# A fused cross-attention and mixture-of-experts block: three weight cuts moved to GpSimd, cuts re-ordered on VectorE, and tile offsets read one by one on SyncE

## The chip, the core and the metric

The kernel runs on one core of one Trainium2 chip. The metric is device time in microseconds (us): 231.2 us for the kernel before, the median of three runs (230.69, 231.2, 231.97).

## The reference

The block works on 2 x 1024 tokens of width 256, in float32. First a gated cross-attention with a context of 77 rows, then a gated feed-forward of two parts: a shared one, and a mixture of 8 experts with the two best of each token.

```python
x = x + tanh(g_xattn) * xattn(layernorm(x), ctx, mask, W, b)
h = layernorm(x)
logits = h @ w_router; top_logits, top_idx = top_k(logits, 2); scores = softmax(top_logits)
moe    = sum over the two chosen experts e: scores * (silu(proj) * gate @ fc2_w[e]),  proj, gate = split(h @ fc1_w[e])
shared = silu(h @ gate_w) * (h @ up_w) @ down_w
x = x + tanh(g_ffn) * (moe + shared)
```

## The kernel before

Every large product is done in three matmuls: an operand is cut into a high part (`hi`, written by ScalarE) and the rest (`lo`, raw minus high), and hi x hi, hi x lo and lo x hi are added up in PSUM. So each of the 30 weight chunks (128 x 512 floats) is loaded by SyncE's queue, cut high by ScalarE (`cut_hi`), and cut low by GpSimd or VectorE (`cut_lo`, L248). `by_pool` (L243) says whose a chunk is: the first 7 and the five of `MID` are GpSimd's, the other 18 VectorE's.

The order of work on each engine is written out by hand; semaphores connect the engines, and an engine takes its instructions strictly in order. The stages are:

1. Attention and second layernorm, in 8 groups of 256 tokens. Into them are woven the router, and then the ranks of the tokens in their experts.
2. The shared feed-forward, in 16 units `n` (four blocks of 512 tokens times four blocks of the inner width). Unit `n` is `gate` and `up` on TensorE, `silu` and `silu_hi` on ScalarE, `product(n)` and `product_lo(n)` on VectorE, `down(n)` on TensorE. TensorE's `gate` of unit n waits until product n-2 has freed its banks (`after(pe, "prod", n - 1)`); then it weaves `down(n-2)` into the `up` of unit n. Two units, `U0` = 14 and 15, are kept back for the very end.
3. Meanwhile, GpSimd scatters the 2048 tokens' rows to the DRAM table `rows` with 32 indirect DMAs (L406), each expert having a region of its own; `MID`'s cuts stand between them. SyncE writes rows of padding behind each region (L279 to L281), the number of rows read from `cnti` by a `value_load` for each of 8 experts.
4. VectorE computes from the counts which expert each of `N_TILES` = 39 tiles of 128 rows belongs to, and where it begins: `t_off` (L936 to L939), between products 7 and 8. SyncE reads the 39 values of `t_off` into registers (L285 to L289), waits for the scatters (`scattered`, L290), and then issues for each tile a transposing DMA of its rows (`xt`, L295) and a small one of its fields (`xinfo`, L296); eight tiles are in flight.
5. The expert tiles: `m_up(t)` (three-way product with `fc1`), SiLU and product, `m_turn_a`, `m_down(t)`, and GpSimd's scatter of the result to `parts` (L446). ScalarE's `m_x(t)` cuts the tile's rows high as soon as the DMA has landed, VectorE's `m_x(t)` cuts them low, and `m_up(t)` waits for that.
6. At the end the two kept-back units, the sums of `parts`, and the output.

Around the change: `cut_later(u)` (L825) does VectorE's cuts that belong behind product u, as many as `LATER[u]` says. From u = 8 on the first of them stood ahead of `product_lo(u)` and the others behind it. Ahead of the first `m_up`, TensorE waits for all 30 cuts (L1307, L1308) and then issues, in this order, `m_up(0)`, `down(13)`, `m_up(1)`, `m_turn_a(0)`, `m_up(2)`.

Of the kernel before, what the change touches and what calls it, by code (L numbers as in the profile page):

```python
# [32 lines left out]
PAD_ROW = E * REGION  # L33
ROW = D + 8
F0, F1, F2, F3 = (D // 2 + i for i in range(4))
N_TILES = (2 * TOK + E * (P - 1)) // P
# [5 lines left out]
CHUNKS = SCH + WCH  # L42
# [5 lines left out]
IN_A = 7  # L48
HELD = 2
U0 = UNITS - HELD  # L50
MID = tuple(IN_A + 2 * i for i in range(5))
LATER = {3: 1, 4: 1, 5: 1, 6: 1, 7: 2, 8: 2, 9: 2, 10: 3, 11: 3, 12: 2}
ORDER = list(range(SCH + 8)) + list(range(SCH + 12, CHUNKS)) + list(range(SCH + 8, SCH + 12))


def build(nc, x, ctx_t, ctx_in, mask, small, W_t, chunks, out):
# [7 lines left out]
    with ExitStack() as ctx:  # L64
# [5 lines left out]
        def sb(name, shape, dt=F32):  # L70
            n = 1
            for d in shape[1:]:
                n *= d
            n *= 2 if dt in (BF16, U16) else 1 if dt is U8 else 4
            h = at_byte(name, shape, dt, here[0])
            here[0] += (n + 31) // 32 * 32
            return h
# [113 lines left out]
        t_off = sb("t_off", [P, N_TILES], I32)  # L191
# [29 lines left out]
        def after(eng, name, value):  # L221
            if not (isinstance(value, int) and value <= 0):
                eng.wait_ge(s[name], value)  # L223
# [13 lines left out]
        def chunk_bufs(i):  # L237
            c = ORDER[i]
            raw_, hi_, lo_ = (sw_raw, sw_hi, sw_lo) if c < SCH else (ew_raw, ew_hi, ew_lo)
            c = c if c < SCH else c - SCH  # L240
            return raw_[:, c, :], hi_[:, c, :], lo_[:, c, :]

        def by_pool(i):  # L243
            return i < IN_A or i in MID

        def chunks_at(slot_):
            return 1 if 1 <= slot_ <= IN_A else 0
# [1 line left out]
        def cut_lo(eng, i):  # L249
            after(eng, "chunk_h", i + 1)  # L250
            raw_, hi_, lo_ = chunk_bufs(i)
            eng.tensor_tensor(out=lo_, in0=raw_, in1=hi_.bitcast(F32), op=ALU.subtract)\
                .then_inc(s["chunk_lp" if by_pool(i) else "chunk_lv"], 1)
# [3 lines left out]
        @block.sync  # L257
        def _(sp):
            def load_x(g):
                b, t = g // (NG // B), GT * (g % (NG // B))  # L260
                sp.dma_start(acc[:, GT * g:GT * g + GT, :], x_v[b, :, t:t + GT, :]).then_inc(x_in[g], 16)

            sp.dma_start(acc[0:P // 2, 0:GT, :], x_v[0, 0:P // 2, 0:GT, :]).then_inc(x_in[0], 16)
            load_x(1)
            sp.dma_start(sm[:], small).then_inc(small_in, 16)
            sp.dma_start(mrow[:], mask).then_inc(mask_in, 16)
            sp.wait_ge(x_in[0], 32)
            for g in range(2, NG):
                load_x(g)

            for i in range(0, CHUNKS, 2):
                c = ORDER[i]
                to = sw_raw[:, c:c + 2, :] if c < SCH else ew_raw[:, c - SCH:c - SCH + 2, :]
                sp.dma_start(to, chunks[c:c + 2].rearrange("c p n -> p c n")).then_inc(chunk_in[i // 2], 16)

            after(sp, "const_r", 7)
            sp.dma_start(rows[PAD_ROW:PAD_ROW + P, :], pad_rows[:].bitcast(U16)).then_inc(s["pads"], 16)
            after(sp, "tb", 2)
            for e in range(E):  # L279
                c = sp.value_load(cnti[0:1, 0, e:e + 1], min_val=0, max_val=TOK)  # L280
                sp.dma_start(rows[bass.ds(c + e * REGION, P), :], pad_rows[:].bitcast(U16)).then_inc(s["pads"], 16)  # L281
            after(sp, "pads", 16 * (E + 1))
            after(sp, "tiles_known", 3)

            off = []  # L285
            for t in range(0, N_TILES, 8):
                off += nc.values_load_multi_w_load_instructions(
                    t_off[0:1, t:min(t + 8, N_TILES)], engines=(mybir.EngineType.SP,), min_val=0, max_val=2 * PAD_ROW,
                    skip_runtime_bounds_check_because="t_off is a row of the table or PAD_ROW, by construction")[1]  # L289
            after(sp, "scattered", 16 * 2 * NT)  # L290
            for t in range(N_TILES):
                i = t % LOADS
                after(sp, "xT_l", t - LOADS + 1)
                after(sp, "w_f", t - LOADS + 1)
                sp.dma_start_transpose(xt[:, i].bitcast(U16), halves[bass.ds(off[t], 2 * P), 0:D]).then_inc(tile_in[i], 16)  # L295
                sp.dma_start(xinfo[:, i, :], halves[bass.ds(off[t], 2 * P), D:ROW].bitcast(F32)  # L296
                             .rearrange("(p h) f -> p h f", h=2)[:, 0, :])\
                    .then_inc(info_in[i], 16)

            for part, landed, buf in ((0, low_in, low_buf), (1, high_in, high_buf)):  # L300
                least = (TOK if part == 0 else 2 * TOK) // P // SLOTS
                n = [sp.value_load(turns_n[0:1, part, p:p + 1], min_val=16 * least, max_val=16 * N_TILES)
                     for p in range(SLOTS)]
                for p in range(SLOTS):
                    sp.wait_ge(part_out[p], n[p])
                for g in range(NS):
                    if g >= 2:
                        sp.wait_ge(landed[g - 2], 16)
                    sp.dma_start(buf[:, ST * g:ST * g + ST, :], parts_v[part, g])\
                        .then_inc(landed[g], 16)  # L310
            for g in range(NS - 1):
                after(sp, "done", g + 1)
                b, t = g // (NS // B), ST * (g % (NS // B))
                sp.dma_start(out_v[b, :, t:t + ST, :], acc[:, ST * g:ST * g + ST, :]).then_inc(s["outs"], 16)
            after(sp, "dn_added", TOK // P)
            sp.dma_start(out_v[B - 1, :, TB - 2:TB, :], acc[:, NT - 2:NT, :]).then_inc(s["outs"], 16)
            for p in range(SLOTS):
                sp.wait_ge(part_out[p], 16 * ((N_TILES + SLOTS - 1 - p) // SLOTS))
            after(sp, "outs", 16 * (NS + 1))

        @block.gpsimd
        def _(pool):
# [74 lines left out]
            def scatter(h, n0, n1):  # L397
                if n0 == 0:
                    after(pool, "fields", 2 * (h + 1))
                    after(pool, "low_expert", h + 1)  # L400
                    after(pool, "const_r", 7)
                    after(pool, "slots", h + 1)
                for n in range(n0, n1):
                    k, i = n % 2, n // 2
                    after(pool, "h_planes", 2 * ((HT * h + i) // GT + 1))
                    pool.indirect_dma_start(  # L406
                        out=rows, out_offset=bass.IndirectOffsetOnAxis(ap=slot[:, h, k, i:i + 1], axis=0),
                        in_=hwords[:, HT * h + i, :], in_offset=None, bounds_check=PAD_ROW - 1, oob_is_err=False,
                    ).then_inc(s["scattered"], 16)
# [30 lines left out]
            scatter(1, 6, 11)  # L440
            cut_lo(pool, MID[4])
            scatter(1, 11, 2 * HT)
            for t in range(N_TILES):
                after(pool, "dst_f", t + 1)
                after(pool, "y_sb", t + 1)
                pool.indirect_dma_start(  # L446
                    out=parts, out_offset=bass.IndirectOffsetOnAxis(ap=dst[:, t:t + 1], axis=0),
                    in_=y_out[:, t % SLOTS, :], in_offset=None, bounds_check=2 * TOK - 1, oob_is_err=False,
                ).then_inc(part_out[t % SLOTS], 16)
# [211 lines left out]
        def _(v):  # L661
# [160 lines left out]
                then(v.tensor_reduce(slotf[:], q[:], X, ALU.add))  # L822
                v.tensor_copy(slot[:, h], slotf[:]).then_inc(s["slots"], 1)

            def cut_later(u, some=slice(None)):  # L825
                mine = [i for i in range(IN_A, CHUNKS) if i not in MID]
                first = sum(m for w, m in LATER.items() if w < u)
                for i in mine[first:first + LATER.get(u, 0)][some]:
                    cut_lo(v, i)
                    after(v, "chunk_lv", mine.index(i) + 1)  # L830

# [58 lines left out]
            second_choice(1)  # L890
            product_lo(3)
            cut_later(3)
            weigh(1)
            product(4)
# [45 lines left out]
            for u in range(8, U0 - 1):  # L940
                product(u)
                if u % FC == 1:
                    add_down(u // FC - 1)
                cut_later(u, slice(0, 1))
                product_lo(u)
                cut_later(u, slice(1, None))

            def m_x(t, p):
                after(v, "xT_h", t + 1)
# [70 lines left out]
        def _(pe):  # L1020
# [283 lines left out]
            gate_up(U0 - 1)  # L1304
            down(U0 - 3)
            down(U0 - 2)
            after(pe, "chunk_lp", IN_A + len(MID))  # L1307
            after(pe, "chunk_lv", CHUNKS - IN_A - len(MID))  # L1308
            after(pe, "sil", U0)
            after(pe, "tiles_known", 3)  # L1310
            e = [expert_of(0)]
# [61 lines left out]
```

## Time and profile before

| | |
|---|---|
| median of three runs | 231.2 us |
| the profiled execution's own time | 231.2 us |
| its span | 229.5 us |
| TensorE matmul, busy | 215.0 us (94%) |
| VectorE busy | 167.8 us (73%) |
| ScalarE busy | 134.0 us (58%) |
| GpSimd busy | 120.1 us (52%) |

The span is the profiled execution from its first to its last instruction; 1.7 us of the time lie around it. PE is TensorE, PEld its weight loads, DVE VectorE, ACT ScalarE, POOL GpSimd, SP SyncE, and a q behind an engine's name means its sequencer, which issues DMAs and reads registers and is not counted as busy. A busy TensorE says that its matmuls follow one another, not at which clock they ran.

### The profile page before, as it was taken

How to read it: one execution, taken by the hardware profiler on the slowest of the kernel's cores; microseconds unless marked ns; L12 is line 12 of the kernel's file. 1: busy time of each engine (PE TensorE's matmuls, PEld its weight loads, DVE VectorE, ACT ScalarE, POOL GpSimd, SP SyncE). 2: the span in 40 equal slices, each digit the busy share in tenths (PEclk: the TensorE clock that was granted, in tenths of full speed). 3: DMA queues.
4: the chain of work that ended last, by engine and by line, in shares of the span. 5: the costliest groups of instructions: out<-in, count | busy, mean ns of one | idle time of the engine just before them, and what ended most of it. 6: DMA issues, size and time to landing. Idle time of an engine off the chain costs nothing.

```text
span 229.5 us, 5076 instructions
## 1 busy us (share of the span) xinstructions
PE 215.0 (94%) x1347; PEld 186.4 (81%) x1347; DVE 167.8 (73%) x516; ACT 134.0 (58%) x332; POOL 120.1 (52%) x175
## 2 busy tenths in 40 slices
PE   7788999999989999969999999999999999999984
PEld 7577899987788788858878888888888888887863
DVE  1978787797756699999966775666666575755794
ACT  2475788888877863344543565656565655655330
POOL 1688889562776887878400244434353434344600
PEclk9999999999999999979999999999999999999999
DMA  5899960000112223522223465545645555308887
GB/s 147 278 389 407 402 251 3 0 0 3 47 72 74 94 71 128 205 96 94 74 46 71 93 104 130 120 115 115 121 107 138 118 102 119 88 33 295 270 269 309
DMA packets 39346, 32.12 MB, mean 140 GB/s; under 512 B 29254, under 2 KB 30539, under 8 KB 39320
## 3 DMA queue, kind: packets, MB, share of 16 engines
q1 hardware_dynamic: 35312, 22.31, 33.9%
q0 software_dynamic: 3408, 8.53, 11.4%
q10 hardware_dynamic: 600, 0.97, 1.3%
q8 instruction: 12, 0.20, 0.4%
q14 instruction: 14, 0.11, 0.2%
HBM read 14.84 MB, written 12.75 MB: 120 GB/s over the span
## 4 chain that ended last, share of the span: by engine, by line
PE 51%; DVE 3%; issue 2%; ACT 1%; DVEq 0%; ACTq 0%
PE bank L1030 40%; PE bank L1293 4%; PE bank L1166 2%; PE bank L1180 2%; PE bank L1187 2%; DVE act_lo L665 1%; DVE acc L745 1%; ACT act_hi L459 0%; PE bank L1215 0%; DVE act L965 0%; DVE acc L1002 0%; ACT act L616 0%; DVE m_xt_lo L665 0%; DVEq L64 0%; DVEq L223 0%
## 5 line engine op out<-in xcount | busy, mean ns | idle before, releaser
L446 POOL DMA_INDIRECT parts<-y_out,dst x39 | 38.8, 996 | 66.8 <-DVE dst L959 46.4
L406 POOL DMA_INDIRECT rows<-hwords,slot x32 | 33.4, 1042 | 12.3 <-issue 10.7
L965 DVE TENSOR_TENSOR act<-act,bank 128x256 f32<-128x256 f32 x39 | 16.4, 422 | 30.4 <-issue 19.1
L616 ACT ACTIVATE act<-bank 128x256 f32<-128x256 f32 x39 | 15.0, 385 | 38.0 <-PE bank L1030 38.0
L1030 PE MATMUL bank<-ew_hi,m_xt_hi 128*128 x78 | 31.3, 401 | 0.6 <-DVE m_xt_lo L665 0.6
L1030 PE MATMUL bank<-ew_hi,m_xt_lo 128*128 x78 | 30.9, 397 | 0.0
L1030 PE MATMUL bank<-ew_lo,m_xt_hi 128*128 x78 | 30.8, 395 | 0.0
L1030 PE MATMUL bank<-ew_hi,act_hi 128*128 x78 | 25.2, 322 | 0.2 <-DVE act_lo L665 0.2
L459 ACT ACTIVATE act_hi<-act 128x512 fp32r<-128x512 f32 x16 | 10.1, 630 | 24.3 <-DVE act L725 14.8
L1030 PE MATMUL bank<-ew_lo,act_hi 128*128 x78 | 21.9, 281 | 0.0
L1030 PE MATMUL bank<-ew_hi,act_lo 128*128 x78 | 21.9, 281 | 0.0
L628 ACT ACTIVATE y_out<-bank,w_t 128x256 f32<-128x256 f32 x39 | 18.5, 475 | 1.7 <-PE bank L1030 1.1
L1030 PEld LDWEIGHTS bank<-ew_hi,m_xt_lo 128*128 128x128 f32 x78 | 14.7, 188 | 3.7
L665 DVE TENSOR_TENSOR act_lo<-bank,act_hi 128x256 fp32r<-128x256 f32 x39 | 16.3, 418 | 1.0 <-ACT act_hi L459 1.0
L1030 PEld LDWEIGHTS bank<-ew_hi,m_xt_hi 128*128 128x128 f32 x78 | 14.8, 190 | 2.8 <-issue 0.8
L459 ACT ACTIVATE m_xt_hi<-xt 128x256 fp32r<-128x256 f32 x39 | 16.4, 420 | 0.6 <-DMA xt<-rows 0.6
L665 DVE TENSOR_TENSOR m_xt_lo<-xt,m_xt_hi 128x256 fp32r<-128x256 f32 x39 | 16.2, 416 | 0.3 <-ACT m_xt_hi L459 0.3
L1030 PEld LDWEIGHTS bank<-ew_lo,m_xt_hi 128*128 128x128 f32 x78 | 14.7, 188 | 1.7
L1293 PEld LDWEIGHTS bank<-ident,act 128*128 128x128 f32 x78 | 10.8, 139 | 5.9 <-issue 0.6
L1293 PE MATMUL bank<-ident,act 128*128 128x128 f32 x78 | 14.9, 273 | 0.4 <-DVE act_lo L665 0.4
L1030 PEld LDWEIGHTS bank<-ew_hi,act_hi 128*128 128x128 f32 x78 | 14.9, 191 | 0.5 <-issue 0.4
L459 ACT ACTIVATE act_hi<-bank 128x256 fp32r<-128x256 f32 x39 | 14.8, 379 | 0.4 <-PE bank L1293 0.4
(186 smaller groups left out, 639.8 us busy)
## 6 DMA issues: line engine op xcount, KB each, us to landing
ew_raw<-in_chunks SPq DMA_DIRECT2D x12, 512.0 KB, 11.1
low_buf<-parts SPq DMA_DIRECT2D x4, 512.0 KB
high_buf<-parts SPq DMA_DIRECT2D x4, 512.0 KB, 4.3
acc<-in_x SPq DMA_DIRECT2D x7, 256.0 KB, 5.1
sw_raw<-in_chunks SPq DMA_DIRECT2D x3, 512.0 KB, 8.3
out<-acc SPq DMA_DIRECT2D x3, 512.0 KB, 2.8
rows<-pad_rows SPq DMA_DIRECT2D x9, 132.0 KB
xt<-rows SPq DMA_TRANSPOSE x39
```

Source lines behind the costliest of these rows:

```text
L406: pool.indirect_dma_start(out=rows, out_offset=bass.IndirectOffsetOnAxis(ap=slot[:, h, k, i:i + 1], axis=0), in_=hwords[:, HT * h + i, :], ...
L446: pool.indirect_dma_start(out=parts, out_offset=bass.IndirectOffsetOnAxis(ap=dst[:, t:t + 1], axis=0), in_=y_out[:, t % SLOTS, :], in_offs ...
L459: return a.activation(out_, in_, ACT.Identity).then_inc(s[name], 1)
L616: a.activation(act[:, p, 0:I], M_H[p][:, 0:I], ACT.Silu).then_inc(s["m_sil"], 1)
L628: a.activation(y_out[:, t % SLOTS, :], M_Y[p][:, 0:D], ACT.Identity, scale=w_t[:, t:t + 1])\
L665: return TT(out_, in_, hi_.bitcast(F32), ALU.subtract).then_inc(s[name], 1)
L965: TT(act[:, p, 0:I], act[:, p, 0:I], M_H[p][:, I:2 * I], ALU.mult).then_inc(s["m_prod"], 1)
L1030: ins = pe.matmul(ps, a, b, start=first and i == 0, stop=last and i == total - 1, skip_group_check=not lone)
L1166: ins = pe.matmul(gate_to[:], x_[:, k, fs], y_[:, k, gs], start=i == 0, stop=i == len(rest) - 1, skip_group_check=True)
L1180: ins = pe.matmul(up_to[:], x_[:, 2 + k, fs], y_[:, k, gs], start=i == 0, stop=i == len(rest) - 1, skip_group_check=True)
L1187: ins = pe.matmul(BD[e][j // 2][:, (j % 2) * D:(j % 2) * D + D], a_[:, m % 2, j * P:j * P + P], w_[:, 4 + b // 2, (b % 2) * D:(b % 2) * D ...
L1293: ins = pe.transpose(M_A[:, k * P:(k + 1) * P], act[:, p, k * P:(k + 1) * P], ident[:])
```

## The change

Three things are edited.

- The chunks of the last three places in the order of loading (`LAST`, places 27 to 29; the weights of expert 3) are cut low by GpSimd, in a row behind its last scatter of rows, and no longer by VectorE. TensorE's two waits count accordingly.
- `LATER` is redistributed over the units (15 cuts and not 18; one and not two behind product 7), and from unit 8 on all cuts of a unit stand ahead of its `product_lo`.
- SyncE reads each of the 39 tile offsets with a `value_load` of its own, with bounds, and not eight at a time with the check of bounds left out.

```diff
-LATER = {3: 1, 4: 1, 5: 1, 6: 1, 7: 2, 8: 2, 9: 2, 10: 3, 11: 3, 12: 2}
+LAST = tuple(range(CHUNKS - 3, CHUNKS))
+LATER = {3: 1, 4: 1, 5: 1, 6: 1, 7: 1, 8: 1, 9: 2, 10: 2, 11: 2, 12: 3}
...
         def by_pool(i):
-            return i < IN_A or i in MID
+            return i < IN_A or i in MID + LAST
...
-            off = []
-            for t in range(0, N_TILES, 8):
-                off += nc.values_load_multi_w_load_instructions(
-                    t_off[0:1, t:min(t + 8, N_TILES)], engines=(mybir.EngineType.SP,), min_val=0, max_val=2 * PAD_ROW,
-                    skip_runtime_bounds_check_because="t_off is a row of the table or PAD_ROW, by construction")[1]
+            off = [sp.value_load(t_off[0:1, t:t + 1], min_val=0, max_val=2 * PAD_ROW) for t in range(N_TILES)]
             after(sp, "scattered", 16 * 2 * NT)
...
             scatter(1, 11, 2 * HT)
+            for i in LAST:
+                cut_lo(pool, i)
             for t in range(N_TILES):
                 after(pool, "dst_f", t + 1)
...
                 if u % FC == 1:
                     add_down(u // FC - 1)
-                cut_later(u, slice(0, 1))
+                cut_later(u)
                 product_lo(u)
-                cut_later(u, slice(1, None))
...
-            after(pe, "chunk_lp", IN_A + len(MID))
-            after(pe, "chunk_lv", CHUNKS - IN_A - len(MID))
+            after(pe, "chunk_lp", IN_A + len(MID + LAST))
+            after(pe, "chunk_lv", CHUNKS - IN_A - len(MID + LAST))
```

## Rows read from the trace of the kernel before

**Rows 1.** The page's part 1: busy time and share of the span.
```profile
PE 215.0 (94%) x1347; PEld 186.4 (81%) x1347; DVE 167.8 (73%) x516; ACT 134.0 (58%) x332; POOL 120.1 (52%) x175
```

**Rows 2.** Chain of waits around the first expert tile: start, us, what.
```profile
114.40 4.19 PE bank L1030 x24
...
118.68 0.64 ACT act_hi L459
...
119.34 0.69 DVE act_lo L665
120.04 0.35 DVE m_xt_lo L665
120.38 0.14 issue
120.52 4.43 PE bank L1030 x24
```

**Rows 3.** Windows: stretch, length, busy by engine, granted clock, DMA share, GB/s.
```profile
89.60:93.82 4.22, 4.22 (x27) 3.69 (x26) 3.81 (x13) 1.65 (x4) 3.31 (x3) 1.00 0.58 198
...
98.00:99.96 1.96, 0.17 (x2) 0.03 (x1) 1.89 (x5) 0.11 (x1) 1.66 (x2) 1.00 0.40 142
99.96:105.83 5.87, 5.87 (x25) 5.04 (x26) 5.68 (x9) 4.20 (x8) 4.77 (x6) 0.71 0.25 92
...
120.52:208.40 87.88, 87.88 (x525) 75.47 (x525) 58.01 (x232) 50.87 (x146) 33.14 (x35) 1.00 0.49 106
```

**Rows 4.** Waits of SyncE's queue, 95 to 121 us: total, times, longest.
```profile
SPq L295 <- DMA rows<-hwords,slot: 11.6, 1, 11.6
SPq L223 <- DVE t_off L939: 1.1, 1, 1.1
SPq L287 <- DMA rows<-pad_rows: 0.5, 1, 0.5
```

**Rows 5.** SyncE's register reads by line: ns min/median/max, first and last start.
```profile
L287 SPq TENSOR_LOAD <-t_off x5: 526/744/1182, 99.8 to 102.5; - x5
...
L280 SPq TENSOR_LOAD <-cnti x8: 10/193/469, 86.9 to 97.0; - x8
...
L302 SPq TENSOR_LOAD <-turns_n x4: 262/266/269, 198.0 to 199.6; - x4
L302 SPq FUSED_REGOPS  x4: 147/158/345, 198.3 to 199.9; - x4
L302 SPq SEQ_ASSERT  x4: 15/18/24, 198.5 to 200.3; - x4
...
L302 SPq TENSOR_LOAD <-turns_n x4: 262/264/283, 211.4 to 213.4; - x4
```

**Rows 6.** Timeline of SyncE's queue: the first tiles' transposing DMAs, start and us.
```profile
115.37 1.32 SPq L295 DMA_TRANSPOSE xt<-rows  x1
...
117.47 1.22 SPq L295 DMA_TRANSPOSE xt<-rows  x1
```

**Rows 7.** Timelines of ScalarE and of VectorE: the second tile's two cuts.
```profile
120.23 0.42 ACT L459 ACTIVATE m_xt_hi<-xt 128x256 fp32r<-128x256 f32 x1 [0.61 <-DMA xt<-rows]
...
120.68 0.43 DVE L665 TENSOR_TENSOR m_xt_lo<-xt,m_xt_hi 128x256 fp32r<-128x256 f32 x1 [0.31 <-ACT m_xt_hi L459]
```

**Rows 8.** The low cuts of the experts' weights by engine, and the comparison for t_off (VectorE's timeline).
```profile
L252 DVE TENSOR_TENSOR ew_lo<-ew_raw,ew_hi x18: 677/684/1800, 76.0 to 116.4; 128x512 fp32r<-128x512 f32 x18
...
L252 POOL TENSOR_TENSOR ew_lo<-ew_raw,ew_hi x6: 1286/1303/1312, 49.8 to 104.0; 128x512 fp32r<-128x512 f32 x6
...
95.96 1.87 DVE L936 TENSOR_TENSOR cmp<-e,t_exp 128x351 f32<-128x351 f32 x1
```

**Rows 9.** GpSimd's first scatter of results in its timeline, with the idle time before it.
```profile
128.86 0.97 POOL L446 DMA_INDIRECT parts<-y_out,dst  x1 [16.75 <-ACT y_out L628]
```

**Rows 10.** Timelines: VectorE's product_lo(12), and TensorE's first matmul of down(12).
```profile
115.81 0.69 DVE L665 TENSOR_TENSOR act_lo<-act,act_hi 128x512 fp32r<-128x512 f32 x1 [0.15 <-DVE ew_lo L252]
...
118.42 0.28 PE L1030 MATMUL bank<-sw_hi,act_hi 128*128 128x256 f32 x1
```

More of the change, by code:

```diff
@@ L823, in slots, with cut_later @@
                 v.tensor_copy(slot[:, h], slotf[:]).then_inc(s["slots"], 1)
-            def cut_later(u, some=slice(None)):
-                mine = [i for i in range(IN_A, CHUNKS) if i not in MID]
+            def cut_later(u):
+                mine = [i for i in range(IN_A, CHUNKS) if i not in MID + LAST]
                 first = sum(m for w, m in LATER.items() if w < u)
-                for i in mine[first:first + LATER.get(u, 0)][some]:
+                for i in mine[first:first + LATER.get(u, 0)]:
                     cut_lo(v, i)
```

## The prediction

> **What bounds the kernel now.** I read four views in this order. The page's busy times first [rows 1]: TensorE is busy for 215.0 of 229.5 us, so a change that touches no matmul can only fill or widen the few holes in TensorE's work. Then the windows [rows 3], to find those holes near the edits. In 98.00 to 99.96 us TensorE works for 0.17 us; in the unit after that the mean granted clock is 0.71, against 1.00 in the unit from 89.60 on. From 120.52 to 208.40 TensorE has not a moment's pause (87.88 of 87.88 us). So whatever shifts the first matmul of the expert stage shifts the end by the same amount. Third, the chain of waits [rows 2]: it runs through the last shared matmuls, then ScalarE's act_hi, VectorE's act_lo and the first tile's m_xt_lo, and reaches the first expert matmul, m_up(0), at 120.52. The tile's rows themselves were there in time. Last, SyncE's queue [rows 4], since it is what brings them: it waited 0.5 us for the rows of padding before the first read of t_off, which starts at 99.8 [rows 5], and 11.6 us for the scatters before the first tile's DMA at 115.37 [rows 6]. That 11.6 us is the only cover that the reading of the offsets has. The point to keep in mind is that it is measured on a queue that is in no busy table.
>
> **The offsets, part by part.** Removed: five reads of eight values each, the first starting at 99.8 and the last at 102.5 [rows 5]. Added: 39 single reads with bounds. The trace has this same call twice in other places, for `cnti` and for `turns_n`. There each value is three instructions, one after the other: a TENSOR_LOAD (median 266 ns), a FUSED_REGOPS (158 ns) and a SEQ_ASSERT (18 ns) [rows 5]; the reads in groups of eight have no such companions. Four calls in a row start from 198.0 to 199.6, so 1.6/3 = 0.53 us apart; the other four from 211.4 to 213.4, 0.67 us apart. The mean is 0.60. Between the reads of `cnti` lie DMAs too, so their spacing of (97.0 - 86.9)/7 = 1.44 us is only a far upper bound. The far lower bound is the read in groups, 744/8 = 0.09 us a value.
>
> 39 x 0.60 = 23.4 us. The start does not move: the padding rows released it, and not t_off, although that comes earlier. 99.8 + 23.4 = 123.2 us, where the scatters had let SyncE go at 115.3. The cover of 11.6 us is used up and 8 us are late. With 0.53 it is 120.5, with 0.67 it is 125.9. To stay hidden a value would have to take (115.3 - 99.8)/39 = 0.40 us.
>
> From there to TensorE: the first transposing DMA starts 0.1 us later, at 123.3. The second tile shows the way that follows with nothing but its DMA to wait for: issued at 117.47 [rows 6], its high cut starts at 120.23 (2.76 us), the low cut 0.45 us later and takes 0.43 us [rows 7], and from there TensorE takes 0.14 us [rows 2]. In sum 3.78 us, so m_up(0) starts at 127.1, which is 6.6 us after 120.52. By the other two spacings it is 124.4 (+3.9) and 129.8 (+9.3). The tiles then come 117.47 - 115.37 = 2.1 us apart, and TensorE takes 2.34 us for one (525 matmuls in 87.88 us, 14 to a tile [rows 3]), so the later ones are in time and the shift is paid once. VectorE has four additions and product 1 queued behind the third tile's cut, which also comes late; I estimate 0.3 us of waiting from that, within the slower clock below.
>
> **The clock.** In the trace TensorE stood still for 1.8 us until 99.96, and then the granted clock fell to a mean of 0.71 over one unit, 5.87 us instead of 4.22 [rows 3]: 1.65 us lost, with the clock at the lower of its two levels, 1.2 GHz, for a part of the stretch. The new pause is longer, from about 120 (or earlier) to 127. I expect the lower level to be granted again and put 1.65 us for it; the bounds are nothing, and twice that.
>
> The page "TensorE: Matmul & The Clock Gate" of the Trainium skill (section "What's actually happening") says that the clock falls back to 1.2 GHz after an idle stretch and returns after a busy one; the trace agrees as far as the fall behind the 1.8 us pause, and by the rule the long pause would be followed by a slow stretch again, as taken.
>
> **The cuts.** VectorE loses three cuts of 0.684 us and GpSimd gains three of 1.303 us [rows 8]. One of VectorE's stood between product 7 and the computation of t_off, whose first comparison took 1.87 us at 95.96 [rows 8]; the cuts' median of 684 and maximum of 1800 ns show the same stretching. Both stretched operations stand beside a GpSimd cut. With 0.7 us less ahead of it, the comparison may escape as well. So product 8, which ended TensorE's pause at 99.96, comes 0.7 to 2 us earlier; the pause shrinks or closes and the slow clock behind it (1.65 us) may go. It is worth 0.7 to 3.4 us at unit 10, and nothing at the end, because m_up(0) now waits for a DMA whose time hangs on 99.8 and the reads alone. The same waiting swallows what the new order costs. In unit 12 two more cuts stand ahead of product_lo(12), which ran at 115.81 where down(12) needed it at 118.42 [rows 10]: 2 x 0.68 = 1.4 us, and up to 1.1 us for each of two collisions with GpSimd's new cuts, so it ends between 117.9 and 120.1, before 127. GpSimd was idle for 16.75 us up to 128.86 [rows 9], and 3 x 1.303 = 3.9 us fit in: its cuts end at about 116.
>
> The page "SBUF — State Buffer" of the Trainium skill (section "SBUF: two separate sides") says that a VectorE operation with two SBUF inputs and a GpSimd operation that reads SBUF exclude each other for a whole instruction. The stretched rows agree (1.87 and 1.80 us), and by the rule each of the three new GpSimd cuts can hold up one operation of VectorE.
>
> **The sum.** 6.6 + 1.65 = 8.25 us on the profiled execution's own 231.2 (a span of 229.5 and 1.7 around it; the median is 231.2 too): 239.4 us.
>
> **The rivals.** (a) The reads are late, but the clock stays up: 231.2 + 6.6 = 237.8. For it speaks that the 0.58 us pause at 119.9 left no mark in the windows; against it, that 1.8 us did. (b) The reads take longer still, as their neighbours' stretching would allow (the grouped reads range from 526 to 1182 ns, a factor above two): at 0.75 us a value they end at 129.1, m_up(0) starts at 132.9, and the time is 231.2 + 12.4 + 1.65 = 245.3.
>
> The page "DMA: Bandwidth & Descriptors" (section "Latency and other measured facts") of the Trainium skill gives about 600 ns as the floor of a tensor_load. The trace has 266 ns, so the measurement decides against it; with 0.6 us and the check's 0.28 us a value, an estimate by that page would be 39 x 0.88 = 34 us and a time near 251.
>
> (c) The other side, and at once the case in which the change does not do what it says: the reads stay hidden, since the checks are dropped or run beside the next load. The load alone is 0.27 us, 39 of them 10.5 us, ended at 110.3, before the scatters. From the point of 0.40 us a value downwards this decides. Then the gain at unit 10 counts, until the first tile's DMA stops it: 115.37 + 3.78 = 119.15 against 120.52, at most 1.4 us, so 229.8 to 230.5. Against it: in both groups of four the next load starts only after the assert. (d) The reads are hidden, but the cuts of unit 12 hold up product_lo(12) until 120.1. Product 13, the high and low parts and the tile's cut follow (0.75 + 0.64 + 0.69 + 0.43), m_up(0) at 122.8 at worst: 231.2 to 233.5.
>
> **How the numbers follow.** Reads late with a slow clock 0.74, (a) 0.09, (b) with the page's variant 0.07, (c) 0.06, (d) 0.04. The likeliest gives 239.4. The range takes in both bounds of spacing and clock: 231.2 + 3.9 = 235.1, and 231.2 + 9.3 + 3.3 = 243.8; (a) lies inside, and (b) to (d), less than 2 in 10, outside. No change here means within 0.5%, about what a measurement of this kernel can tell: 230.0 to 232.4. Slower is the first three and half of (d), 0.92; half of (c) and half of (d) fall within the band, 0.05; faster 0.03.
>
> **What would show it.** On SyncE's queue: 39 TENSOR_LOADs on the line of the offsets, 0.53 to 0.67 us apart, with as many SEQ_ASSERTs; its wait for the scatters gone; the first DMA_TRANSPOSE at about 123. ScalarE's first m_xt_hi waiting some 6 us for DMA xt<-rows, m_up(0) at about 127 with clock near 0.5 behind it, and the pause before unit 10 shorter. The forecast is wrong if no assert appears or the last read ends before 115.3. If the reads are as said and the time is not, the fault lies in the clock or in what follows m_up(0).

## The result, and the profile after

The changed kernel takes 240.25 us (median of four runs, 238.93 to 242.0) against 231.58 us in the same comparison: 1.038 of the time before, with a 95% interval of 1.031 to 1.046. The forecast was 239.4 us, in a range of 235.1 to 243.8. The execution that was profiled took 240.49 us and has a span of 238.8 us, 9.3 us more than the span before.

The views follow in the order of the argument. First the page's busy times; they answer to [rows 1].

```profile
PE 216.5 (91%) x1347; PEld 187.2 (78%) x1347; DVE 168.6 (71%) x513; ACT 134.2 (56%) x332; POOL 124.4 (52%) x178
```

TensorE's sum of busy time has grown by 1.5 us though its instructions are the same in number: some of them ran slower. The other 7.8 us of the span are idle. GpSimd has three instructions more and VectorE three fewer.

SyncE's reads of the offsets by line, with shortest, median and longest duration in ns and the first and last start; and its queue's first two issues for tiles, in the timeline. They answer to [rows 5] and [rows 6].

```profile
L286 SPq TENSOR_LOAD <-t_off x39: 14/267/506, 100.7 to 122.5; - x39
L286 SPq FUSED_REGOPS  x39: 6/147/454, 101.0 to 122.8; - x39
L286 SPq SEQ_ASSERT  x39: 3/18/18, 101.3 to 123.0; - x39
...
123.17 1.31 SPq L292 DMA_TRANSPOSE xt<-rows  x1
124.75 0.39 SPq L293 DMA_DIRECT2D xinfo<-rows  x1
```

There are 39 loads with 39 checks, and (122.5 - 100.7)/38 = 0.57 us from one load to the next. The first tile's DMA is issued right behind the last check, at 123.17 and not at 115.37. The line for the wait on the scatters, 11.6 us in [rows 4], has disappeared from the queue's waits: the scatters had long landed.

The waits of ScalarE, VectorE and TensorE between 95 and 135 us: who waited for whom, total, times, longest.

```profile
ACT m_xt_hi L458 <- DMA xt<-rows: 8.6, 3, 5.6
...
DVE m_xt_lo L664 <- ACT m_xt_hi L458: 8.3, 3, 5.4
PE bank L1028 <- DVE m_xt_lo L664: 6.3, 1, 6.3
```

One late DMA, seen three times: ScalarE waits 5.6 us for the first tile, VectorE for ScalarE, TensorE for VectorE. These are not three losses; only TensorE's 6.3 us counts.

Windows of the changed kernel: stretch, length, then each engine's busy time, granted clock, share of the DMA engines, GB/s. They answer to [rows 3].

```profile
97.85:98.97 1.12, 0.00 (x1) 0.04 (x1) 1.09 (x4) 0.12 (x1) 0.82 (x2) 1.00 0.45 158
...
120.66:126.93 6.27, 0.00 (x2) 0.01 (x1) 0.75 (x2) 0.42 (x1) 0.00 (x0) 0.74 0.14 28
126.93:130.44 3.51, 3.51 (x10) 2.93 (x11) 0.92 (x5) 0.80 (x2) 0.00 (x0) 0.50 0.37 69
...
126.93:234.43 107.50, 105.37 (x614) 89.81 (x614) 71.34 (x250) 57.22 (x159) 38.80 (x39) 0.98 0.58 137
```

The same stretch of the kernel before, from m_up(0) to the last matmul:

```profile
120.52:226.06 105.54, 103.74 (x614) 88.56 (x614) 71.31 (x250) 56.83 (x159) 38.84 (x39) 1.00 0.56 139
```

This is the balance. m_up(0) starts at 126.93, 6.4 us after 120.52. From there to the last matmul it takes 107.50 us against 105.54, 2.0 us more: for the first 3.51 us the granted clock is 0.50, the lower level of 1.2 GHz, and TensorE gets through only ten matmuls in them. The last 0.9 us lie behind the last matmul (238.8 - 234.4 against 229.5 - 226.1), in the output; neither edit touches it, and it is no more than one execution differs from another (the stretch is 3.3 to 4.4 us long in the traces, whatever the edit). 6.4 + 2.0 + 0.9 = 9.3.

### The profile page after: what moved, and what is told of

Read it like the earlier page. It is cut to its first block, busy times and chain, and to the rows that moved or that the text cites. A ratio compares the mean times of both kernels' runs of the same rounds, so it can differ in the third digit from the quotient of the medians.

```text
span 238.8 us, 5190 instructions
## 1 busy us (share of the span) xinstructions
PE 216.5 (91%) x1347; PEld 187.2 (78%) x1347; DVE 168.6 (71%) x513; ACT 134.2 (56%) x332; POOL 124.4 (52%) x178
## 4 chain that ended last, share of the span: by engine, by line
PE 59%; SPq 12%; issue 8%; DVE 8%; POOL 4%; DMA 3%; ACT 3%; DVEq 0%; POOLq 0%; ACTq 0%
PE bank L1028 41%; SPq L286 7%; PE bank L1291 3%; PE bank L1062 3%; PE bank L1074 2%; SPq L282 2%; DMA xt<-rows 2%; DMA acc<-in_x 2%; PE bank L1102 1%; PE bank L1164 1%; DVE act_lo L664 1%; SPq L281 1%; DVE acc L740 1%; PE bank L1112 1%; SPq L292 1%
## 5 line engine op out<-in xcount | busy, mean ns | idle before, releaser
L403 POOL DMA_INDIRECT rows<-hwords,slot x32 | 34.0, 1062 | 12.3 <-issue 10.7
L1028 PE MATMUL bank<-ew_lo,m_xt_hi 128*128 x78 | 31.3, 401 | 0.0
```

The lines of the kernel that those rows point to most:

```text
L403: pool.indirect_dma_start(out=rows, out_offset=bass.IndirectOffsetOnAxis(ap=slot[:, h, k, i:i + 1], axis=0), in_=hwords[:, HT * h + i, :], ...
L1028: ins = pe.matmul(ps, a, b, start=first and i == 0, stop=last and i == total - 1, skip_group_check=not lone)
```

## The experiments

Medians are given with the ratio to the kernel before, measured on the same chip beside it, and its 95% interval.

### The reads alone

The kernel before with the 39 single reads and nothing else:

```diff
-            off = []
-            for t in range(0, N_TILES, 8):
...
+            off = [sp.value_load(t_off[0:1, t:t + 1], min_val=0, max_val=2 * PAD_ROW) for t in range(N_TILES)]
```

> The kernel before with nothing changed but the 39 tile offsets read one by one with bounds. Theory (the reads alone make the loss): the last read ends near 122.5 us, m_up(0) starts near 126.5, and the time is 239 to 241 us, the same as with the whole change. Rival (the cuts share in the loss): under 238.5 us, with the whole change clearly slower than this.

Measured: 240.67 us, ratio 1.043 (1.040 to 1.046), so the whole loss without any moved cut. Reads, first tile DMA and m_up(0) (timeline of TensorE, with the idle time before it in brackets):

```profile
L285 SPq TENSOR_LOAD <-t_off x39: 13/267/486, 101.1 to 122.6; - x39
...
123.25 1.31 SPq L291 DMA_TRANSPOSE xt<-rows  x1
...
127.08 0.79 PE L1026 MATMUL bank<-ew_hi,m_xt_hi 128*128 x1 [6.49 <-DVE m_xt_lo L661]
```

The DMA and m_up(0) start where they do in the changed kernel, within 0.2 us. The rival, that the cuts share in the loss, falls. The cuts' effects, gain and loss, are swallowed by the same wait.

### The cuts alone

The changed kernel with the reads in groups of eight again.

> The changed kernel with the offsets read eight at a time again; the moved cuts and the new order stay. Theory (the cuts' effects are hidden behind the late rows, and by themselves are small): TensorE's pause before unit 10 is 1.1 us with no slow clock behind it, but down(12) waits some 1.5 us for product_lo(12) behind three stretched cuts, m_up(0) starts at 119.5 to 122, and the time is 230.5 to 233 us. Rival (the cuts alone cost several us): over 234 us. Second rival (the cuts alone are a gain that the reads hid): under 230 us.

Measured: 232.38 us, ratio 1.0086 (1.0056 to 1.0117). So the cuts and the new order by themselves are a loss of about 2 us. The pause before unit 10 is gone in this trace (1.1 us had been expected), but TensorE stands still in another place, for twice the 1.5 us expected. Its timeline at the first matmul of down(12), VectorE's third cut of unit 12, and GpSimd's three cuts:

```profile
117.97 0.36 PE L1032 MATMUL bank<-sw_hi,act_hi 128*128 128x256 f32 x1 [3.04 <-issue]
...
112.72 4.41 DVE L253 TENSOR_TENSOR ew_lo<-ew_raw,ew_hi 128x512 fp32r<-128x512 f32 x1
...
112.81 3.77 POOL L253 TENSOR_TENSOR ew_lo<-ew_raw,ew_hi 128x512 fp32r<-128x512 f32 x3
```

A single VectorE cut, 0.68 us elsewhere, takes 4.41 us. It ends 0.55 us after the last of GpSimd's three cuts: it was held up for the whole run of them. down(12) waits 3.04 us for product_lo(12) behind it. m_up(0) nevertheless starts at 120.39, about where it does in the kernel before (120.52); but behind the pause, from 118.7 to 121.5, the granted clock is 0.50. How the 2 us divide between the wait and the clock was not tested.

### Single reads without the check

```diff
-            off = [sp.value_load(t_off[0:1, t:t + 1], min_val=0, max_val=2 * PAD_ROW) for t in range(N_TILES)]
+            off = [nc.values_load(t_off[0:1, t:t + 1], engines=(mybir.EngineType.SP,), min_val=0, max_val=2 * PAD_ROW,
+                                  skip_runtime_bounds_check_because="t_off is a row of the table or PAD_ROW, by construction")
+                   for t in range(N_TILES)]
```

> The changed kernel with its 39 offsets still read one by one, but without the check of bounds. Theory (the price of a value is load plus check, 0.27 + 0.28 us, and 0.40 us is the point where the cover ends): a value takes 0.30 us, the reads end near 112.5, before the scatters, and the time is that of the cuts alone, 230.5 to 233 us. Rival (reading one by one costs by itself, the check is hardly to blame): 236 us or more.

Measured: 233.03 us, ratio 1.0123 (1.0081 to 1.0165).

```profile
L286 SPq TENSOR_LOAD <-t_off x39: 261/270/501, 100.1 to 112.3; - x39
...
114.19 1.31 SPq L294 DMA_TRANSPOSE xt<-rows  x1
```

(112.3 - 100.1)/38 = 0.32 us a value, below the 0.40 us at which the cover ends. The reads end before the scatters and cost nothing: the time is that of the cuts alone, within 0.7 us. Reading one by one uses up cover too, but it is the check of bounds that takes it past the end.

### Fewer single reads

The changed kernel with 32 single reads, and the last seven values in one group.

> The changed kernel with 32 of the 39 offsets read one by one with bounds, and the last seven in one read without. Theory (every single read costs 0.56 us on the queue and nothing is hidden any more beyond 27 of them): the first tile's DMA starts 6 x 0.56 = 3.4 us earlier than with 39, near 119.8, m_up(0) near 123.5, and the time is 3 to 4 us below that of the changed kernel, 236 to 237.5 us. Rival (the loss does not follow the count): within 1 us of the changed kernel.

Measured: 236.93 us, ratio 1.020 (1.012 to 1.029), 3.3 us below the changed kernel's median of another chip.

```profile
L286 SPq TENSOR_LOAD <-t_off x32: 121/268/505, 100.9 to 119.1; - x32
...
120.67 1.31 SPq L296 DMA_TRANSPOSE xt<-rows  x1
...
124.50 0.79 PE L1032 MATMUL bank<-ew_hi,m_xt_hi 128*128 x1 [3.75 <-DVE m_xt_lo L668]
```

With seven reads fewer and a grouped one in their place (0.95 us long) the first DMA is 2.5 us earlier, m_up(0) 2.4 us; 3.4 us had been expected. The interval lies below the changed kernel's (1.031 to 1.046), so the loss follows the count, by this one further point.

### Reads spread over the tiles

The kernel before with single, checked reads: 22 ahead of the scatters, each of the other 17 just before its tile's DMA.

```diff
+            off = [offset(t) for t in range(22)]
...
             for t in range(N_TILES):
                 i = t % LOADS
+                if t >= len(off):
+                    off.append(offset(t))
```

> The kernel before with all 39 offsets read one by one with bounds, the first 22 ahead of the wait for the scatters and each of the other 17 just ahead of its tile's DMA. Theory (what costs is only how long the reads push back the first tile's DMA): the first 22 take 12.4 us and are over by 113, the first DMA starts at 115 as before; a tile then takes SyncE 2.5 us and TensorE 2.33 us, but eight tiles are in flight and 17 x 0.17 = 2.9 us of lead is there; the time is that of the kernel before within 0.7 us. Rival (any read on the queue costs what it takes): 234 us or more.

This missed, and the rival stands: the four times lie between 236.7 and 241.5 us, and even the shortest is 5.5 us above the 231.26 of the kernel before. How large the loss is stays open. m_up(0) was on time (120.56), and the loss came later. The queue's timeline of this kernel, then of the kernel before:

```profile
163.42 1.22 SPq L296 DMA_TRANSPOSE xt<-rows  x1
...
206.47 1.21 SPq L296 DMA_TRANSPOSE xt<-rows  x1
...
210.73 5.98 SPq L310 DMA_DIRECT2D low_buf<-parts  x4
```

```profile
196.07 1.20 SPq L295 DMA_TRANSPOSE xt<-rows  x1
...
205.78 5.57 SPq L309 DMA_DIRECT2D low_buf<-parts  x4
```

From 163.42 to 206.47 the queue issues 16 more tiles at 2.69 us each, TensorE needs 2.33 us for one. My sum had 2.5 us a tile and 2.9 us of delay; by this trace the queue falls behind by 16 x 0.36 = 5.8 us. The last tile's DMA goes out 10.4 us later than before (in the kernel before the queue is ahead of TensorE and waits for it), and the loads of `low_buf` behind it in the same queue 5.0 us later. A read is cheap only where the queue has nothing to issue that somebody needs.

### Filling the pause

To separate the slow clock from the wait, 26 matmuls of the identity by itself, whose results nobody reads, were put in front of m_up(0):

```diff
             after(pe, "tiles_known", 3)
+            for _ in range(26):
+                pe.matmul(bank[0][:, 0:P], ident[:], ident[:], start=True, stop=True)
```

> The changed kernel with 26 more matmuls of the identity by itself on TensorE, into a bank that nobody reads at that time, ahead of m_up(0), where TensorE waits some 6 us for the first tile. Theory (the slow clock behind the pause costs 1.75 us of the loss): m_up(0) starts when it did, near 127, the granted clock stays 1.00 behind it, and the time is 1.2 to 2 us below that of the changed kernel. Rival (the slow clock is hidden by waits for VectorE and the tiles, so that it costs nothing): the same time as the changed kernel within 0.5 us.

> The changed kernel once more, on the same chip and beside the same runs as the one with the extra matmuls. Both theories: 239.5 to 241 us. It is there for the comparison alone.

> The changed kernel with 26 extra matmuls of the identity in TensorE's pause before m_up(0), once more. Theory (the slow clock behind the pause costs about 1.5 us): 1 to 2 us below the changed kernel of the same call. Rival (the difference seen so far, 0.95 us between medians of two chips, is chance): within 0.5 us of it.

Measured: the first time 239.3 us, ratio 1.037 (1.035 to 1.040); the second time 239.99 us, ratio 1.039 (1.035 to 1.044), beside the changed kernel with 239.56 us, ratio 1.037 (1.031 to 1.043). In time there is no gain that can be measured. The traces say why. Windows of the first execution, then of the second:

```profile
120.64:126.36 5.72, 5.72 (x52) 5.53 (x50) 0.25 (x1) 0.42 (x1) 0.00 (x0) 1.00 0.14 23
126.94:130.44 3.50, 3.50 (x21) 3.14 (x22) 1.17 (x5) 0.97 (x3) 0.00 (x0) 1.00 0.35 67
...
126.94:232.92 105.98, 103.73 (x614) 88.46 (x614) 71.28 (x250) 57.33 (x159) 38.78 (x39) 1.00 0.58 139
```

```profile
118.40:125.20 6.80, 5.98 (x28) 6.01 (x29) 2.04 (x3) 0.63 (x1) 0.00 (x0) 0.50 0.10 19
125.20:129.20 4.00, 4.00 (x38) 4.00 (x37) 1.27 (x5) 0.83 (x2) 0.00 (x0) 0.99 0.35 71
```

In the first the filling worked: clock 1.00 all through, m_up(0) at 126.94 as in the changed kernel, and 105.98 us from there to the last matmul instead of 107.50. That is 1.5 us for the clock, in one execution. In the second the pause before down(12) was 3.04 us, the clock had fallen by 118.4, the first 3.3 us of the filling ran at 0.50, so that it ended late, and m_up(0) came at 129.23. The tile would have allowed it 3.0 us earlier: its DMA was issued at 122.48, and 122.48 + 3.78 = 126.26. In these two traces the filling helped where the clock was still up and did harm where it had already fallen; that the two cancel over many executions would fit the times, but is not shown. The 1.5 us are thus read from a pair of traces, and not confirmed in time: the 1 to 2 us expected of the second measurement missed, and its rival, within 0.5 us, stands.

### The order in unit 12, and who is held up

The cuts-only kernel (grouped reads) with the old order again, one cut ahead of product_lo and the others behind it:

```diff
-                cut_later(u)
+                cut_later(u, slice(0, 1))
                 product_lo(u)
+                cut_later(u, slice(1, None))
```

> The changed kernel with the offsets read eight at a time and with the old order in units 8 to 12 (one cut ahead of product_lo, the others behind it); GpSimd keeps its three new cuts. Theory (the loss of 1.6 us that the cuts make by themselves is the wait of down(12) behind product_lo(12)): the pause before down(12) falls from 3.0 to at most 1 us, and the time is 0.5 to 1.5 us below that of the kernel with the new order, 230.8 to 231.8 us. Rival (GpSimd's cuts hold VectorE up whatever the order): the same 232.4 us.

Measured: 234.07 us, ratio 1.0117 (1.0073 to 1.0162), beside 1.0086 for the new order; the intervals overlap. The pause before down(12) is still 1.74 us. The theory falls, the rival stands: the order gains nothing. VectorE's product_lo(12), and GpSimd's cuts:

```profile
113.35 4.41 DVE L668 TENSOR_TENSOR act_lo<-act,act_hi 128x512 fp32r<-128x512 f32 x1 [0.15 <-DVE ew_lo L253]
...
113.43 3.77 POOL L253 TENSOR_TENSOR ew_lo<-ew_raw,ew_hi 128x512 fp32r<-128x512 f32 x3
```

Now product_lo(12) itself takes 4.41 us; it too has both inputs in SBUF. Of these two instructions, whichever stands there is held up.

From the same kernel, with VectorE's cuts of unit 12 done in earlier units:

```diff
-LATER = {3: 1, 4: 1, 5: 1, 6: 1, 7: 1, 8: 1, 9: 2, 10: 2, 11: 2, 12: 3}
+LATER = {3: 1, 4: 1, 5: 1, 6: 1, 7: 1, 8: 2, 9: 2, 10: 3, 11: 3}
```

> As the kernel with the old order and the grouped reads, but VectorE's 15 cuts are all done by unit 11, so that none of them meets GpSimd's three (2, 2, 3, 3 behind products 8 to 11, none behind 12). Theory (what the cuts lose, they lose where both engines cut at once): no VectorE cut above 0.7 us after 112, no pause before down(12), m_up(0) held by its DMA alone at 118.5 to 119.5, and the time is 229.3 to 230.3 us, below the kernel before. Rival (the gain at unit 10 is taken back in any case by the rows' arrival): 230.5 to 231.5 us, the same as before.

Measured: 231.33 us, ratio 1.0015 (0.998 to 1.005), the same as before, as the rival said. The theory was right only in that VectorE's cuts after 112 run free. In the profiled execution, which at 233.95 us is the longest of the twelve, product_lo(11) took 4.31 us instead, down(12) waited 1.85 us and m_up(0) started at 123.39.

And with GpSimd's three cuts broken up in addition:

```diff
             for i in LAST:
+                if i == LAST[1]:
+                    after(pool, "act_l", U0 - 1)
                 cut_lo(pool, i)
```

> As the kernel without cuts of VectorE in unit 12 (grouped reads), but GpSimd waits for product_lo(12) between its first and its second of the three new cuts, so that no three of them stand in a row beside VectorE. Theory (a VectorE operation with two inputs in SBUF is held up until a whole run of GpSimd's cuts is over, 4.4 us for three): product_lo of units 11 and 12 takes at most 2 us instead of 4.3, no pause before down(12) above 0.3 us, m_up(0) at 118.5 to 120, and the time is 229.3 to 230.5 us, 0.3 to 1 per cent below the kernel before. Rival (the hold-up moves to product_lo(13) or to the first tile's cut): the same time as the kernel before within 0.3 per cent.

Measured: 230.76 us, ratio 1.0005 (0.9972 to 1.0038). VectorE's product_lo(12) and product_lo(13), GpSimd's cuts, and the first tile:

```profile
114.09 1.25 DVE L670 TENSOR_TENSOR act_lo<-act,act_hi 128x512 fp32r<-128x512 f32 x1 [0.70 <-ACT act_hi L464]
...
116.69 1.80 DVE L670 TENSOR_TENSOR act_lo<-act,act_hi 128x512 fp32r<-128x512 f32 x1 [0.70 <-ACT act_hi L464]
...
113.46 1.31 POOL L253 TENSOR_TENSOR ew_lo<-ew_raw,ew_hi 128x512 fp32r<-128x512 f32 x1
115.41 2.53 POOL L253 TENSOR_TENSOR ew_lo<-ew_raw,ew_hi 128x512 fp32r<-128x512 f32 x2 [0.64 <-DVE act_lo L670]
...
118.98 0.50 PE L1035 MATMUL bank<-ew_hi,m_xt_hi 128*128 x1 [1.73 <-DVE m_xt_lo L670]
```

The 4.4 us are gone, the longest hold-up is 1.80 us, and no pause before down(12) is left. The mechanism is as supposed: each held operation ends 0.55 us or so after the last GpSimd cut of its row. The gain in time that was expected did not come, though, and the rival stands: product_lo(13) was held up by the other two cuts, and m_up(0) waits 1.73 us for the tile. Its DMA was issued at 115.05, and 115.05 + 3.78 = 118.8; the remaining 0.15 us are the tile's cut behind product_lo(13). In this trace the arrival of the scattered rows is the next bound.

### One cut fewer behind product 7, alone

The kernel before with `LATER` 7: 1 and 8: 3.

> The kernel before with one cut moved from behind product 7 to behind product 8, and nothing else. Theory (the pause before unit 10 and the slow clock behind it come from VectorE being late by one cut and one held-up comparison): the pause falls from 1.8 to about 1 us or less, no slow clock behind it, m_up(0) at 118.5 to 120, and the time is 0.5 to 1.5 us below the kernel before. Rival (all of it is swallowed by the wait for the first tile's rows): the same time within 0.3 us.

Measured: 231.42 us, ratio 0.9988 (0.9955 to 1.0022). The rival's time stands: whatever unit 10 gains does not reach the end. Why is not shown by the profiled execution, which at 235.05 us is the longest of the twelve: its first DMA went out at 116.84 and m_up(0) started at 122.63. No version tried is measurably faster than the kernel before.

## Why the prediction was right, point by point

- **The price of a read.** Forecast 0.60 us a value, measured 0.57. The three instructions of the read were known from `turns_n` [rows 5]; the unchecked kernel shows both parts, 0.32 us without the check. The variant by the Trainium skill's page "DMA: Bandwidth & Descriptors" (section "Latency and other measured facts"), 600 ns for a load and a time near 251 us, is decided against by the measurement: 267 ns and 240.25 us.
- **The cover.** The 11.6 us of [rows 4] were used up, and the first DMA went out at 123.17; forecast 123.3. Two small misses cancelled in it: the reads started at 100.7 and not at 99.8, because the padding rows before them took longer in this execution (the first reads of the experiments lie between 99.3 and 102.2), and each was 0.03 us cheaper.
- **From the DMA to TensorE.** 3.78 us forecast, 126.93 - 123.17 = 3.76 measured. m_up(0) at 127.1 was forecast, 126.93 came.
- **The tiles behind the first** were in time, as forecast; the shift is paid once. The estimated 0.3 us of waiting for VectorE appears as a pause of 0.31 us before the second turn, at 134.90.
- **The clock.** Forecast 1.65 us. The granted clock was 0.50 for 3.51 us behind m_up(0). The forecast counted the wait for VectorE within these 1.65 us; together they measured 2.0 us. The pair of traces with and without the filling gives 1.5 us for the clock. The bounds of nothing and of twice the value were wide, but only traces of single executions narrow them.
- **Unit 10.** The pause there shrank from 1.79 to 1.12 us with the clock at 1.00 behind it, and the gain reached the end in no kernel. That the smaller pause saved the slow clock is not shown: with the reads alone and the old cuts the pause was 1.71 us, and from 100.36 to 106.00 the granted clock was 1.00 there too. The comparison did escape, as forecast; the multiplication behind it was held up in its place, for 2.06 us, and product_lo(9) after it for 1.96 us, which made a second pause of 0.98 us inside unit 11, ahead of down(9).
- **The cuts in unit 12: here a step was mis-sized.** The sum took 1.1 us for each of two collisions, each GpSimd cut holding up one VectorE operation. It stands in no total, only in the bound of product_lo(12) and in rival (d). What happens is that one operation is held up by the whole run: 3.10 us in the changed kernel (its timeline of VectorE, the first cut of unit 12, below), 4.41 in the cuts-only kernel. product_lo(12) still ended at 118.9, inside the 117.9 to 120.1 forecast, since the others then went free. Under the reads it cost nothing. Without them it is rival (d), whose 231.2 to 233.5 held the measured 232.4 us, in part by luck: product_lo(12) ended at 117.9 there and not at 120.1, and the slow clock behind the pause is not in (d).

```profile
113.66 3.10 DVE L253 TENSOR_TENSOR ew_lo<-ew_raw,ew_hi 128x512 fp32r<-128x512 f32 x1
```

- **Rival (c)** was refuted by 39 SEQ_ASSERTs on the queue, and its turning point of 0.40 us a value stands between two measured kernels: 0.32 us is hidden, 0.57 us is not.
- **The sum**, 8.25 us, against 9.3 between the two profiled executions and 8.7 between the medians. The difference of 1.05 us is the 0.9 us in the output of that one execution, 0.3 us more behind m_up(0) and 0.2 us less ahead of it.

## What to carry to other kernels

Cost what an issuing queue does between two DMAs: its register reads are in no busy table, and a per-value read with a bounds check (0.57 us here against about 0.1 in an unchecked group of eight) is free only up to the wait that covers it. Look for the same call elsewhere in the trace; eight instances far from the edit gave the price to 5%. And when work moves from VectorE to GpSimd, do not line it up in a row beside VectorE operations that read only SBUF.

## What the runs showed of the hardware

A VectorE operation that collides with GpSimd's cuts does not get its turn between two of them. It waits until the row of cuts is over, and where both work on 512 columns it ends some 0.55 us later: 1.25 to 2.47 us for a single cut, 3.1 to 4.4 us for three, against 0.68 alone. Having begun first does not protect it: with the reads alone, a VectorE cut that started at 104.48 met a GpSimd cut that started at 105.08, and took 2.47 us. An operation that reads a PSUM bank went free: product(12) of the changed kernel took 0.75 us at 112.99, inside GpSimd's row. Two SBUF inputs are not needed, though: the conversion of t_off, with one, took 1.20 us and not 0.29 beside GpSimd's cut in the cuts-only kernel. The Trainium skill's page "SBUF — State Buffer" (section "SBUF: two separate sides") has the exclusion as one for a whole instruction; measured, it spans back-to-back instructions, with 4.41 us for a run of 3.77. A wait on a semaphore between GpSimd's cuts broke it up.

The pause before down(12) was 1.74 us in one profiled execution of the changed kernel and 3.04 in another, and down(12) started at much the same time, 119.04 and 118.75. The traces show what differs: in the first, GpSimd's cut at 103.9 held up product_lo(9), TensorE paused for it inside unit 11 and came to down(12) later. In the second that cut came at 105.0 and held up a weight cut instead, and there was no pause in unit 11. The other kernels with the changed cuts and the new order fall into the same two groups (0.98 to 0.99 us in unit 11 with 1.72 to 1.74 before down(12), or none with 3.04). What decides between them was not tested.
